# First product and row transposes of a block at full 128-column width, the rest in 64-column halves

**Trace summary.** The page is one execution under the profiler, slowest core; times in us unless marked ns, Lnnn a source line. Parts: engine busy times, 40 slices in busy tenths (PEclk is TensorE's granted clock), DMA queues, the critical chain, the costliest instruction groups (busy, mean ns, idle before and its releaser), DMA issues.

```text
span 443.9 us, 15734 instructions
## 1 busy us (share of the span) xinstructions
PE 382.7 (86%) x5561; PEld 245.6 (55%) x5561; DVE 351.0 (79%) x1271; ACT 308.5 (70%) x674; POOL 278.8 (63%) x364
## 2 busy tenths in 40 slices
PE   8898977999999979979989888978855989998881
PEld 8345443444545535544444444434745979998871
DVE  4678989987798898898898989798752667887761
ACT  2566685798888778778878756561852679888870
POOL 4233447585755798788887866755777600277776
PEclk9999998999999999999999969989886999999998
DMA  9915800000000000000000000102545322233310
GB/s 215 245 47 187 213 1 1 0 1 2 2 0 4 7 21 20 13 21 20 20 20 21 14 26 25 38 25 72 153 134 124 88 50 66 73 89 87 84 43 25
DMA packets 38437, 25.48 MB, mean 57 GB/s; under 512 B 13270, under 2 KB 35800, under 8 KB 38104
## 3 DMA queue, kind: packets, MB, share of 16 engines
q1 hardware_dynamic: 33384, 17.57, 16.4%
q0 software_dynamic: 4096, 6.43, 4.5%
q10 hardware_dynamic: 880, 0.48, 0.7%
HBM read 14.11 MB, written 10.21 MB: 55 GB/s over the span
## 4 chain that ended last, share of the span: by engine, by line
PE 45%; DVE 18%; issue 13%; ACT 9%; POOL 7%; SPq 6%; DVEq 1%; DMA 1%; ACTq 0%; POOLq 0%
PE bank L1769 7%; PE bank L1575 7%; PE bank L1750 6%; PE bank L1496 5%; SPq L509 3%; DVE mx L1228 3%; PE bank L1604 3%; PE bank L1617 3%; PE bank L1593 2%; DVE sm L1236 2%; ACT pt L844 2%; POOL rows_hbm L669 2%; POOL pn L693 2%; DVE gs L1043 2%; PE bank L1578 2%
## 5 line engine op out<-in xcount | busy, mean ns | idle before, releaser
L693 POOL TENSOR_TENSOR pn<-pe_,rs 128x512 f32<-128x512 f32 x64 | 67.4, 1052 | 70.0 <-DVE rs L1239 69.8
L1575 PE MATMUL bank<-aa,bd 64*64 64x256 f32 x512 | 71.2, 395 | 11.9 <-ACT pt L844 8.3
L669 POOL DMA_INDIRECT rows_hbm<-rowb,posu x64 | 64.9, 1014 | 22.2 <-issue 15.7
L710 POOL DMA_INDIRECT out<-bt,oidx x44 | 44.2, 1004 | 45.0 <-DVE bt L1373 34.4
L1578 PE MATMUL bank<-pt,bt 64*64 64x256 f32 x512 | 71.2, 396 | 0.0
L932 ACT ACTIVATE aa<-bank 128x512 f32<-128x512 f32 x91 | 55.0, 604 | 20.4 <-PE bank L1750 19.3
L856 ACT ACTIVATE pe_<-sc 128x512 f32<-128x512 f32 x64 | 40.6, 634 | 40.1 <-DVE sc L1231 33.0
L1228 DVE TENSOR_REDUCE mx<-bank 128x8 f32<-128x512 f32 x64 | 43.9, 685 | 21.6 <-PE bank L1575 21.3
L1575 PEld LDWEIGHTS bank<-aa,bd 64*64 64x64 f32 x512 | 33.8, 134 | 45.7 <-issue 32.7
L816 ACT COPY zs<-bank 128x512 f32<-128x512 f32 x64 | 37.1, 580 | 13.3 <-PE bank L1578 13.2
L1231 DVE TENSOR_TENSOR sc<-bank,mx 128x512 f32<-128x512 f32 x64 | 44.3, 692 | 2.2
(11 more groups left out here) (292 smaller groups left out, 959.8 us busy)
## 6 DMA issues: line engine op xcount, KB each, us to landing
zs<-rows_hbm SPq DMA_DIRECT2D x91, 66.0 KB
wloc<-in_L_conv_w_local SPq DMA_DIRECT2D x2, 1152.0 KB, 8.9
rows_hbm<-zrow SPq DMA_DIRECT2D x1, 1848.0 KB, 15.5
rows_hbm<-zrow SPq DMA_DIRECT2D x28, 66.0 KB
x_sb<-in_x SPq DMA_DIRECT2D x3, 512.0 KB, 10.9
wloc<-in_w SPq DMA_DIRECT2D x1, 1024.0 KB, 5.2
wloc<-in_w_last SPq DMA_DIRECT2D x1, 1024.0 KB, 8.0
rows_hbm<-rowb,posu POOLq DMA_INDIRECT x64, 2.3
```

The source lines that it names most:

```text
L669: nc.gpsimd.indirect_dma_start(out=rows_hbm, out_offset=bass.IndirectOffsetOnAxis(ap=posu[:, t:t + 1], axis=0), in_=rowb[:, t], in_offset= ...
L693: nc.gpsimd.tensor_tensor(pn[:, v % 2, :].rearrange("p (h j) -> p h j", h=HEADS), pe_[:, v % 2], rs[:, v % 2].unsqueeze(2).broadcast_to([P ...
L1575: scored = nc.tensor.matmul(dots[v % 2][same, w * 2 * P:(w + 1) * 2 * P], xq[same, t % 2, 2 * v + w], aa[same, t % 2, :, j0:j0 + WT], star ...
```

**Timings so far.**

- Time before: 446.91 us (446.05 to 448.9)
- Profiled execution: 445.73 us, its span 443.9 us
- PE matmul busy: 382.7 us (86%), 5561 instructions
- DVE busy: 351.0 us (79%)
- ACT busy: 308.5 us (70%)
- POOL busy: 278.8 us (63%)
- 338 to 390 us: PE / DVE / ACT / POOL busy: 49.0 / 35.9 / 39.8 / 15.8 us
- 390 to 434 us: PE / DVE / ACT / POOL busy: 37.7 / 32.3 / 35.1 / 33.6 us
- Granted TensorE clock in these two stretches: 0.97 and 1.00 of full speed

**Reference program.**

```python
gate_logits = xf @ Wg + bg                      # 8 experts
top_w, top_i = jax.lax.top_k(gate_logits, 2)
top_w = jax.nn.softmax(top_w, axis=-1)
...
for e in range(E):
    h = jax.nn.gelu(xf @ W1[e] + b1[e], approximate=False)   # 64 -> 256
    out = out + w_dense[:, e:e + 1] * (h @ W2[e] + b2[e])    # 256 -> 64
return out.reshape(B, L, D)
```

**Change tried.**

`rows_t` and `ffn1` use the 128 columns of the weights in one instruction instead of two halves. The bias matmul and the second product in `ffn2` stay in halves.

```diff
--- before.py
+++ after.py
@@ -1728,8 +1728,7 @@
                 wait(pe, row_in[j % SLOTS], 16 * (j // SLOTS + 1))
                 wait(pe, xt3_ready, j - 1)
                 flat = xr[:, j % SLOTS, 0:C].bitcast(F16)
-                for m in HALVES:
-                    last = nc.tensor.transpose(half(xtb[j % 2])[m, 0:P], flat[:, m], ident16[:])
+                last = nc.tensor.transpose(half(xtb[j % 2])[:, 0:P], flat, ident16[:])
                 last.then_inc(xt3_done, 1)
 
             def ffn1(j):
@@ -1746,9 +1745,8 @@
                     x, k = q // 2, q % 2
                     for h in range(2):
                         w1c = weights_of(j)[:, x, 0:R_W2].bitcast(F16)[:, h * HID + k * P:h * HID + (k + 1) * P]
-                        for m in HALVES:
-                            last = nc.tensor.matmul(hidb[j % 2][m, q * P:(q + 1) * P], w1c[:, m], xtt[:, j % 3],
-                                                    start=(h == 0), stop=(h == 1))
+                        last = nc.tensor.matmul(hidb[j % 2][:, q * P:(q + 1) * P], w1c, xtt[:, j % 3],
+                                                start=(h == 0), stop=(h == 1))
                 last.then_inc(hid_done, 1)
 
             def ffn2(j):
```

**Predicted.** TensorE was taken to set the pace until about 385 us, then GpSimd's output scatters. Width changes of 4.5 to 9 us, less perhaps 1 us for shorter gaps, gave +5.5 us: 452.4 us, range 446 to 459 us.

**Effect.** The edit cost 0.9% of the run time.

The changed kernel takes 450.26 us, median of 20 runs (446.39 to 451.39), beside 446.34 us for the kernel before, median of 20 (442.59 to 449.18). The ratio is 1.009, 95% interval 1.0064 to 1.0116: about 4 us, or 0.9%, slower. The profiled execution's span is 448.9 us, 5.0 us longer than before.

What follows compares the result with a forecast made beforehand.

Steps and rivals of the forecast that it cites:

- full-width matmuls and pairs of halves stream equally fast: First product on TensorE: eight full-width matmuls take 0.46 us, eight pairs of halves 0.45 us, called a draw.
- a change of width: TensorE, second to first product and turned rows to bias: two added per block, each estimated at 0.05 to 0.1 us.
- the discount: Quarter-array rows showed some 0.1 us for each width change; the estimate for this stage was 0.05 to 0.1 us.
- the term: Cost of the added width changes on TensorE: 0.1 to 0.2 us a block, 4.5 to 9 us over 45 blocks.
- 45 blocks whose loss moves the end one for one: Last stage before 385 us: TensorE sets the pace at 1.02 us a block, so its losses there delay the end fully.
- shorter gaps without a releaser: TensorE in the last stage: fewer instructions should shorten its gaps that nothing releases, perhaps by 1 us.
- the blocks still fit into GpSimd's time: Behind 385 us: TensorE's blocks mostly still fit in the 1.31 us between GpSimd's output scatters.
- sum of +5.5 us: Whole kernel: the predicted net slowdown from width changes and shorter gaps, giving 452.4 us.
- The way to the other side: TensorE: 64/128-column changes cost nothing, as weights load behind the running matmul; only fewer instructions count, about 445 us.

**Why the kernel became slower, and by no more than this.**

The main cause of the +4 us is the change of width on TensorE's array. Each block now goes from 64-column weights to 128-column ones and back. In the chain of waits the first full-width matmuls behind halves start 0.10 us late, and the first halves behind full-width ones 0.12 us late, so a block takes 1.25 us instead of 1.02. With the transpose alone at full width a block took 1.25 us as well (451.6 us in all, beside 445.7 for the kernel before), with the first product alone 1.25 us (451.1 us), and with the same matmuls in an order that has four changes instead of two 1.51 us (469.5 us in all). The Trainium skill, "TensorEngine Tiling (Array Packing)", section Key Properties, says that a switch of the tiling mode drains TensorE, while a step to another tile of the same mode doesn't. The runs here agree in so far as each switch costs 0.10 to 0.15 us and a step from one half to the other nothing; the draining itself no trace here shows.

Point by point:

- The prediction held that full-width matmuls and pairs of halves stream equally fast. They do: 57 ns for each full-width one, 56 ns for a pair, and the first product's columns cost 0.46 and 0.45 us.
- It priced a change of width at 0.05 to 0.1 us, from quarter-array matmuls of the attention layer. It measured 0.10 to 0.12: the price read from those rows without the discount was the better one. Per block the term was 0.1 to 0.2 us and is 0.23. This step was sized too low. The trace before had the price nearer by: its two blocks with a full-width matmul of one column between the halves took 1.25 us instead of 1.02.
- It held that TensorE passes a block every 1.02 us until 385 us, and so counted 45 blocks whose loss moves the end one for one. There are 34: thirteen blocks were through before 329 us, ahead of TensorE's wait for rows, and the first of the 44 scatters needs block 47. They took 40.8 us, 1.20 us each, because TensorE also waited for VectorE and ScalarE and ran the first of them at the lower clock. This step was counted too high. 34 x 0.23 = 7.8 us, within the 4.5 to 9 us given for the term, by luck, since the two errors nearly cancel.
- It took 1 us off for shorter gaps without a releaser. Between the restart at 337.9 us and block 47, where time lost moves the end, the kernel before has no such gap, so there this was worth nothing. Still only 5.4 of the 7.8 us were lost there, mainly for a reason which the prediction did not have: in the blocks that only add to the accumulator, TensorE's waits for VectorE had made the kernel before about 3 us longer, and they make the changed one 0.5 us longer. The two blocks that had changes of width already take off 0.4 us more, and the lower clock behind the restart (granted 0.63 from 338 to 346 us, before 0.81) adds 1.1.
- The gaps are behind block 47. There TensorE before the change stopped every 4.2 us, for up to 0.7 us, while 16 KB of instructions came in each time; the changed kernel needs fewer per us and has none of these stops between 390 and 431 us. So only 2.7 of 9.9 us were lost there. This did not pay back any of the first loss, as GpSimd sets the pace there, but it kept a second one away. Had the stops stayed, a block would have taken 1.25 us, its mean there with them, + 0.23 = 1.48 us, more than GpSimd's 1.31, and the end would have moved by some 43 x 0.17 = 7 us more; that is an estimate.
- It said that behind 385 us the blocks still fit into GpSimd's time. They do: 44 scatters took 56.3 us from first to last before and 55.7 after, the last starts 4.9 us later, though the last block's GELU starts 8.3 us later. The slack is nearly gone: with four changes a block it was used up.
- Its sum of +5.5 us (the middle of its terms is 6.75 - 1 = 5.75) is the shift of the first scatter to the tenth. That is luck: the price was too low, the blocks were too many, and the 1 us taken off stood for 2.4 us of other things. In whole runs the medians differ by 3.9 us. Why by less than in the profiles stays open; the restart of TensorE behind its wait for rows alone lies anywhere between 335.6 and 339.7 us in the profiled executions of six of the kernels. The ratio of 1.009 lies just inside the 1% that had been given less chance than a greater loss.
- The way to the other side, that a change between 64 and 128 columns costs nothing because the weights load behind the running matmul, is refuted by the run with the transpose alone at full width.

That the stops are the supply of instructions rests on two things: their period is that of the 16 KB transfers, and with 16 more instructions a block but the same columns, blocks between stops stayed at 1.05 to 1.08 us while the mean block rose to 1.45 us and the stops stayed about 4 us apart. The run with the transpose alone at full width fits in: it still had ten transfers between 390 and 434 us, 4.4 us each, and no stop until 432 us, as its blocks of 1.25 us ask for instructions just slowly enough. A run with waits added instead couldn't show it, since its 16 more instructions a block cost 66 ns each by themselves. The 4 us are no fixed bound: from 362 to 381.5 us the kernel before took in six such transfers, 3.8 us apart, without a stop. What sets the rate of the supply wasn't tried.

**What to carry to other kernels.**

Count the changes of array width in a loop, not the matmuls: one full-width matmul among halves cost as much as nine. If a part of the loop has to stay in halves, keep all of it in halves, or put all full-width work behind one another; the time went down from 1.51 us a block with four changes to 1.25 with two and 1.02 with none, but no kernel with all of the block at full width was tried. Before you credit a change with fewer instructions, or charge it for more, look whether the engine stops without a releaser at even distances: there the number of instructions per microsecond is the likely limit, and a cost elsewhere in the loop can be partly free. The same holds for a loop in which the engine waits for another one in some rounds: a pace read from two neighbouring rounds is not the pace of the stretch.

**What the runs showed of the hardware.**

- A change between 128*64 and 128*128 weights costs TensorE 0.10 us one way and 0.12 us the other at full granted clock, and 0.15 us where the halves behind it are those of the fp32 second product.
- Where TensorE stopped without a releaser, some 256 instructions came in every 4 us: one 16 KB transfer every 4.2 us in the kernel before and 4.0 us with more matmuls, with stops of 0.1 to 1.1 us. At 4.4 us for one there were no stops, and for 19 us of the kernel before there were none at 3.8 us either. The Trainium skill, "Runtime: NRT & Kernel Launch", section Instruction fetch mechanics, says that instructions come in blocks of 16 KiB, 256 of them, with which the trace agrees, and that the fetch is hidden by the pace at which they are issued. In these two kernels it isn't hidden, and the measurement decides.
- Waits that had long been met, set between matmuls, cost 66 ns for each instruction that they added (16 a block, 1.25 to 2.30 us). Three were written behind each matmul, and the profile shows one more instruction for each.
